# Smaller filler blocks behind each expert's rows, and tiles of filler spread over two halves of a dummy block

## What was changed

Each expert's rows are followed by 256 rows of filler instead of 512. The dummy block is filled in the channel mix stage alone. Tiles of filler read the first or the second half of the dummy block, by the parity of the tile's number, so that two in a row hold different token numbers, and the line that marked each of them as a change of expert is gone; the first of them still differs from the tile before in its expert's number and is marked by that.

```diff
@@ Route.plan
         link(dve.tensor_tensor(self.change[:, 0, 1:], trow[0:1, 1, 1:], trow[0:1, 1, 0:XTILES - 1], ALU.not_equal))
-        link(dve.scalar_tensor_tensor(self.change[:, 0, :], trow[0:1, 1, :], float(E), self.change[:, 0, :], ALU.is_ge, ALU.max))
         link(dve.tensor_tensor(self.change[:, 1, :], self.change[:, 0, :], m.const[0:1, C_STEP:C_STEP + XTILES], ALU.mult))
         link(dve.tensor_tensor(self.change[:, 0, :], self.change[:, 1, :], m.const[0:1, C_LANDED:C_LANDED + XTILES], ALU.add))
         dve.tensor_scalar(m.tile_landed[:], self.change[:, 0, :], float(T4 * 16), None, ALU.max)
-        dve.tensor_scalar(m.tile_row[:], trow[0:1, 0, :], float(DUMMY), None, ALU.add)
+        link(dve.scalar_tensor_tensor(self.change[:, 1, :], trow[0:1, 1, :], float(E), m.const[0:1, C_HALF:C_HALF + XTILES], ALU.is_ge, ALU.mult))
+        dve.scalar_tensor_tensor(m.tile_row[:], trow[0:1, 0, :], float(DUMMY), self.change[:, 1, :], ALU.add, ALU.add)
@@ Route.fill_tails
-            rows = self.xs[bass.ds(r, ROWS), :].rearrange("(p r) d -> p (r d)", p=P)
-            eng.dma_start(rows, self.m.filler[:].rearrange("p r d -> p (r d)")).then_inc(self.filled, 16)
+            rows = self.xs[bass.ds(r, ROWS // 2), :].rearrange("(p r) d -> p r d", p=P)
+            eng.dma_start(rows, self.m.filler[:, 0:T4 // 2, :]).then_inc(self.filled, 16)
@@ Route.all_filled
-    def all_filled(self, eng):
-        eng.wait_ge(self.filled, (E + 1) * 16)
+    def all_filled(self, eng, blocks):
+        eng.wait_ge(self.filled, blocks * 16)
@@ channel_mix, on SyncE
-            route.all_filled(sp)
+            route.all_filled(sp, E + 1)
@@ attention, on ScalarE
             route.fill_tails(act, range(E // 2, E))
-            route.fill_dummy(act)
@@ attention, on SyncE
-            route.all_filled(sp)
+            route.all_filled(sp, E)
@@ Feed.rows_of_tile
-        r = sp.value_load(self.m.tile_row[0:1, bass.ds(i, 1)], min_val=0, max_val=DUMMY)
+        r = sp.value_load(self.m.tile_row[0:1, bass.ds(i, 1)], min_val=0, max_val=DUMMY + ROWS - n * P)
@@ constants
+    c[:, C_HALF:C_HALF + XTILES] = [t % 2 * (ROWS // 2) for t in range(XTILES)]
```

More of the change, by code:

```diff
@@ L49 @@
 C_STEP = C_LANDED + XTILES
-NCONST = C_STEP + XTILES
+C_HALF = C_STEP + XTILES
+NCONST = C_HALF + XTILES
 TOKENS = TILES * P
```

## What the kernel has to compute

```python
def _L0_ffn_ref(x, router_w, w1_w, w1_b, w2_w, w2_b, wg_w, wg_b):
    probs = softmax(einsum('bsd,ed->bse', x, router_w))
    token_probs, probs_idx = top_k(probs, 2)
    ...
    def body(acc, params):
        y = gelu(einsum('bsd,fd->bsf', x, wgw) + wgb)       # F = 512
        h = y * (einsum('bsd,fd->bsf', x, w1w) + w1b)
        out = einsum('bsf,df->bsd', h, w2w) + w2b
        return (acc + out * g[..., None], None)
```

## Where the time went without the edit

| what | us |
|---|---|
| median of 3 runs | 1491.84 |
| lowest, highest | 1487.99, 1492.36 |
| the profiled execution's own time | 1489.89 |
| its span in the profile | 1488.1 |
| TensorE busy in the span | 1252.8 (84%) |
| VectorE busy | 1102.5 (74%) |
| GpSimd busy | 885.5 (60%) |
| GpSimd, indirect adds to the residual, both stages | 232.2 and 230.0 |

### Profiler output for the unedited kernel

The page is one execution under the profiler, slowest core; times in us unless marked ns, Lnnn a source line. Parts: engine busy times, 40 slices in busy tenths (PEclk is TensorE's granted clock), DMA queues, the critical chain, the costliest instruction groups (busy, mean ns, idle before and its releaser), DMA issues. The chain is left out here.

```text
span 1488.1 us, 28330 instructions
## 1 busy us (share of the span) xinstructions
PE 1252.8 (84%) x7756; PEld 1005.4 (68%) x7756; DVE 1102.5 (74%) x3322; ACT 792.3 (53%) x1259; POOL 885.5 (60%) x705
## 2 busy tenths in 40 slices
PE   3656689888829999999897599999649999998894
PEld 1434357666618888888887266666528888888884
DVE  5999958888846776677787369988646677667883
ACT  5656447666504444444554399999214444445552
POOL 4666415777753666665556317777635676665674
PEclk9788899999959999999999799999769999999998
DMA  5000001222254766667786212222255676668783
GB/s 158 1 0 0 1 1 44 64 64 64 68 172 119 150 149 146 140 136 174 184 201 134 64 29 80 77 71 64 64 173 134 147 150 149 146 136 188 187 213 66
DMA packets 140446, 160.20 MB, mean 108 GB/s; under 512 B 28338, under 2 KB 103346, under 8 KB 140340
## 3 DMA queue, kind: packets, MB, share of 16 engines
q1 hardware_dynamic: 89380, 119.11, 27.3%
q0 software_dynamic: 49088, 35.95, 16.4%
q10 hardware_dynamic: 1872, 3.91, 0.7%
HBM read 109.73 MB, written 49.17 MB: 107 GB/s over the span
## 5 line engine op out<-in xcount | busy, mean ns | idle before, releaser
L1269 ACT ACTIVATE experts_gelu<-bank,b_bg 128x512 f32<-128x512 f32 (+1 forms) x376 | 217.9, 583 | 372.3 <-PE bank L1212 369.4
L1187 POOL DMA_INDIRECT residual_rows<-experts_y_tm,experts_places x142 | 232.2, 1635 | 158.9 <-DMA residual_rows<-experts_y_tm,experts_places 58.2
L1187 POOL DMA_INDIRECT out<-experts_y_tm,experts_places x142 | 230.0, 1620 | 158.3 <-DMA out<-experts_y_tm,experts_places 58.9
L1210 PE MATMUL bank<-experts_x_high,experts_w_up_high 128*128 128x512 f32 (+1 forms) x752 | 272.3, 362 | 5.5 <-DVE experts_hidden L1304 4.8
L1237 PE MATMUL bank<-w_down,experts_hidden 128*128 128x128 f32 x2272 | 269.5, 275 | 1.6 <-issue 1.6
L1237 PEld LDWEIGHTS bank<-w_down,experts_hidden 128*128 128x128 f32 x2272 | 265.5, 192 | 5.6 <-issue 1.9
L1212 PE MATMUL bank<-experts_x_high,experts_w_up_low 128*128 128x512 f32 (+1 forms) x752 | 255.7, 340 | 0.0
L1211 PE MATMUL bank<-experts_x_low,experts_w_up_high 128*128 128x512 f32 (+1 forms) x752 | 254.9, 339 | 0.0
L1304 DVE SCALAR_TENSOR_TENSOR experts_hidden<-bank,b_bg,experts_gelu 128x512 f32<-128x512 f32 (+1 forms) x376 | 222.6, 617 | 42.4 <-ACT experts_gelu L1269 32.3
L1210 PEld LDWEIGHTS bank<-experts_x_high,experts_w_up_high 128*128 128x128 f32 x752 | 142.2, 189 | 24.2 <-DVE experts_hidden L1304 6.1
L1212 PEld LDWEIGHTS bank<-experts_x_high,experts_w_up_low 128*128 128x128 f32 x752 | 142.2, 189 | 17.5
(11 more groups left out here) (298 smaller groups left out, 2390.4 us busy)
## 6 DMA issues: line engine op xcount, KB each, us to landing
w_up<-in_moe_up SPq DMA_DIRECT2D x94, 512.0 KB
w_down<-in_moe_down SPq DMA_DIRECT2D x94, 320.0 KB, 2.9
x_tm<-expert_rows_in SPq DMA_DIRECT2D x48, 264.0 KB, 4.1
x_tm<-expert_rows_in SPq DMA_DIRECT2D x46, 132.0 KB, 4.0
residual<-in_x SPq DMA_DIRECT2D x16, 256.0 KB, 2.9
residual_rows<-residual SPq DMA_DIRECT2D x16, 256.0 KB, 2.3
residual<-residual_rows SPq DMA_DIRECT2D x16, 256.0 KB, 3.1
out<-residual SPq DMA_DIRECT2D x16, 256.0 KB, 2.4
```

The source lines that it names most:

```text
L1187: pool.indirect_dma_start(res, bass.IndirectOffsetOnAxis(ap=ids[q][:, j:j + 1], axis=0), yt[q][:, j, :], None, compute_op=ALU.add).then_in ...
L1210: pe.matmul(out, lh, rh, start=True, stop=False)
L1269: act.activation(gl[c % 2][:, 0:n * P], psG[c % 2][:, 0:n * P], ACT.Gelu, bias=bu[b][:, HID + c:HID + c + 1]).then_inc(gelu_done, 1)
```

## On the chip

Run time went down by 0.55%.

The changed kernel took 1484.43 us (median of 5 runs, 1481.86 to 1486.73), the kernel before 1492.36 us in the runs beside it (5 runs, 1487.99 to 1495.98): a ratio of 0.9945, 95% interval 0.9926 to 0.9965, or about 8 us. The forecast was 1477 us with a range up to 1483. The profiled execution of the changed kernel took 1485.41 us.

The account below looks back on a forecast made before the run. The prediction took GpSimd's accumulating stores, not TensorE, to end both experts stages. Savings of 5.3 (first stage), 8.5 (second) and 1 us (fills), about 15 us, took 1491.8 to 1477 us, between 1473 and 1483.

Parts of the forecast that it names:

- The mechanism: Ends of both experts stages: filler tiles count as changes and wait for the tile before; four and two waits go.
- First stage, forecast 5.3 us: End of first experts stage: last tile's stores start at 819.9 instead of 825.20 us, and attention starts that much earlier.
- Second stage, forecast 8.5 us: End of second experts stage: last tile's stores, then bound by its data, start at about 1471.5 instead of 1480.06 us.
- this case: Second experts stage: the first of the five supposed filler tiles is a real tile; saving 7 us instead of 8.5.
- Fills, forecast 1 us: Attention stage: smaller fills share DMA engines with the last row sends, shortening SyncE's 2.7 us wait; 1 us back.
- The sum and its range: Whole kernel: 5.3 + 8.5 + 1, about 15 us, off 1491.8 gives 1477 us, between 1473 and 1483.
- The level of 1491.8 us: Whole kernel before the change: the time from which the forecast subtracted its savings.
- The strongest way to the other side: Unwaiting stores crowd DMA engines, pairs last as long as before, smaller fills delay sends 3 us: 1495 us; slower got 0.01.

## Looking back

### Why the prediction was wrong in size

What the change did: five waits for the landing of a store went away at the ends of the two experts stages. There GpSimd's accumulating stores were the last thing to finish, so the waits lay on the path that sets the end. That is the main cause of the gain: with the waits alone freed the kernel took 0.9954 of the time before, with the fills alone changed 1.0007. The table gives the times from store to store in all eight profiles (us). The first column of times is the stretch ahead of the first stage's tail. The last one is how long VectorE waited in that stretch for stores to land, before it could overwrite the token numbers that they read:

| kernel | 1st stage, tile 27 to 42 | 1st, tile 44 to 46 | 2nd, tile 43 to 46 | VectorE's wait, 1st, tile 27 to 42 |
|---|---|---|---|---|
| before | 82.0 | 12.7 | 18.4 | 0 |
| before, second profile | 90.1 | 13.1 | 18.5 | 9.2 |
| smaller fills only | 79.2 | 12.6 | 17.9 | 0 |
| waits free in the 2nd stage only | 87.6 | 12.0 | 11.1 | 7.4 |
| waits free in the 1st stage only | 86.5 | 7.7 | 20.1 | 9.2 |
| waits free in both, fills of before | 86.6 | 7.7 | 11.1 | 3.1 |
| whole change | 88.3 | 7.6 | 11.1 | 4.0 |
| whole change, second profile | 86.7 | 8.7 | 11.2 | 8.8 |

- **The mechanism** was right: filler tiles waited for each other, their stores end both stages, and the first filler tile of each run keeps its wait, as it differs in expert from the tile before. With the waits free in both stages and the old fills, the kernel took 0.9954 of the time before (interval 0.9934 to 0.9975), near the whole change's 0.9945.
- **First stage, forecast 5.3 us:** the tail went from 12.0 to 13.1 us down to 7.6 to 8.7, so 4.7 us on the mean. Right in the tail; whether all of it reaches the kernel's time is open, see below.
- **Second stage, forecast 8.5 us: a term too large.** The prediction took all five of the last waits in that stage for filler tiles. Only the last four tiles are filler, so three waits went, not four: the tail fell from 18.4 to 11.1 us in the first profiles, 7.2 us, and by 7.6 on the mean of all eight. The prediction named this case and gave it 7 us, but put the other into its sum. It was also wrong that the last stores would wait for data: the data were ready at 1473.97 us, the stores started at 1475.71, behind GpSimd's own 1.86 us a store.
- **Fills, forecast 1 us: none seen.** With the smaller fills alone the kernel took 1.0007 of the time before; the interval, 0.9981 to 1.0034, leaves room for 1 us. But the wait that was to shrink did not: SyncE waited for the row sends 2.3 to 2.8 us in the three profiles with the fills of before and 1.8 to 2.9 in the five with the smaller ones. That the fills lengthened this wait was argued from their being in flight together; no row had shown it.
- **The sum and its range: the step that failed most.** The prediction took all that the two tails save as a saving of the whole kernel, with the rest unmoved, and left 6 us on the upper side for everything else. With the terms as measured the sum is 4.7 + 7.6 = 12 us and the time 1480, not 1477. The kernel took 1484.43: some 8 us less than before where 15 were forecast, and 8.7 us on the mean of three measurements. The level of 1491.8 us was right, as the kernel before had medians of 1492.0 to 1492.4 us in all three comparisons. But the rest does not stay unmoved from one execution to the next: the kernel before took 1483 to 1497 us in 27 runs of one session. One source shows in the table: the same instructions for tiles 27 to 42 of the first experts stage took 79.2 to 90.1 us in kernels whose waits in that stage were those of before, and 86.5 to 88.3 with the freed ones, which all lie behind this stretch. In the first profile of either kernel it happened to be 82.0 before and 88.3 after, which hid about half of the saving in the two traces (5.1 + 7.2 us saved, 4.5 us seen).
- **The strongest way to the other side** named by the prediction, that stores which no longer wait would each take longer, did not happen: behind the first filler tile of the second stage the stores follow each other 1.86 us apart, and the last one lands 1.6 to 1.8 us after its row ends, as before.

The Trainium skill, in "DMA: Bandwidth & Descriptors", section "Anatomy of one DMA — SWDGE (gpsimd) path", puts a fixed cost of about 2.0 us on a DMA issued by GpSimd and most of it on the receipt of the write. The trace agrees roughly where little else moves: 1.6 to 2.0 us from the end of the row to the landing in the last three tiles of either stage. That fixed time, plus some 0.8 us until the next store starts, is what each freed wait was made of.

What stays open: the three measurements with both stages' waits free gave 0.9945, 0.9954 and 0.9927, on the mean 8.7 us of 1492, where the tails show 12. Two of the three intervals end short of 12 us (at 11.0 and 9.8). Most of the 12 us do reach the end outside the stretch of tiles 27 to 42: the span less this stretch averages 1393.9 us in the three profiles with both stages' waits free and 1404.7 in the three with none free, 10.8 us less. The stretch of tiles 27 to 42 averages 87.0 us in the four profiles with the first stage's waits freed and 84.7 in the four without, which would fit, but the latter alone spread over 11 us. Nor does any run show a way in which the change could reach back to it: that all four profiles with freed waits have the long stretch may be chance, as two of the four without have it too. So whether the 3 us are chance isn't settled. Likewise the first stage's gain is plain in its tail, but the times don't prove that it reaches the end: with only that stage free the ratio was 0.998 (interval 0.9958 to 1.0003), and with only the second free it was 0.9939 (0.992 to 0.9958), as good as with both.

### What to carry to other kernels

A wait that guards memory against two accumulating stores can be bought off with a second place to write to; what it is worth is read at the end of a stage, where nothing else runs behind it: landing time plus restart, times the number of waits, and no less than the issuing engine's own pace allows. Count the waits by what the plan makes of each tile, not by how alike they look: a change of expert and a filler tile wait equally long. And compare two profiles of the unchanged kernel before a difference between two kernels' stretches is given a cause, or a range a width.

### What the runs showed of the hardware

The time from the end of an indirect accumulating store's row to its landing was longer where more else moved. DMA share and rate are the last two columns of these stretches of the kernel before: the first two hold 256-row tiles with their weight loads, the last two the ends of the stages.

```profile
700.00:760.00 60.00, 54.06 (x433) 51.56 (x431) 47.78 (x142) 31.60 (x61) 33.50 (x20) 0.97 0.79 192
760.00:800.00 40.00, 36.12 (x297) 34.19 (x295) 32.98 (x101) 22.01 (x43) 26.47 (x16) 1.00 0.84 198
805.00:830.00 25.00, 9.65 (x81) 9.10 (x79) 12.09 (x25) 4.42 (x8) 14.38 (x8) 0.77 0.32 36
1459.00:1485.00 26.00, 9.94 (x83) 9.40 (x82) 8.05 (x25) 2.88 (x7) 12.41 (x8) 0.78 0.33 38
```

At a DMA share of 0.79 to 0.84 the trace's landing records give 1.8 to 4.5 us from the end of a tile's last store to its landing (tiles 28 to 41; up to 5.7 in the changed kernel), at 0.32 to 0.33 mostly 1.6 to 2.3.

In the first experts stage late landings can hold up VectorE as well: it waits for a landing before it overwrites the token numbers in `experts_places`, which an earlier store reads. VectorE's waits (us in total, times, longest) in the longest of the stretches, tiles 27 to 42 of the first stage in the second profile of the kernel before, 718.84 to 808.94 us:

```profile
DVE experts_places L1318 <- DMA residual_rows<-experts_y_tm,experts_places: 9.2, 7, 2.4
```

This wait is absent in the two profiles with a short stretch (79.2 and 82.0 us) and takes 3.1 to 9.2 us in the six with a long one (86.5 to 90.1). It does not measure the stretch, though: the stretch of 88.3 us has 4.0 us of it, that of 86.5 has 9.2. Late landings alone do not bring it about either: the same tiles of the second stage took 78.6 to 80.7 us in all eight profiles, without this wait in any, although their stores landed 3.0 to 3.3 us after the row's end on the mean (tiles 27 to 41), those of the first stage after 2.6 to 3.6. What tips the first stage into the long form was not tried.
